# Softmax row normalisers in groups of four tiles, and the weights' maxima two slots apart, in an attention and FFN kernel

## The diff under test

One reciprocal and one scalar_tensor_tensor make the normalisers of the four tiles of a group, in slot 4q + 5, where each tile had a reciprocal and a tensor_scalar in the slot after its own. The powers of two now come from a small table z_up that GpSimd fills at the start, and row_sum and out_scale are laid out by group. In a head the maxima are read back from DRAM in slot 5 (6 before), the scales are made in slot 10 (8), the weights of q and k are scaled and split in slot 11 (9), those of v and o in slot 13 (11), and the next weights are loaded in slot 15 (13).

```diff
--- before.py
+++ after.py
@@ -49,6 +49,7 @@
     NG = H * QT
     GROUPS = NG // 4
     PV_WIDE, PV_NARROW, OUT_WIDE, OUT_NARROW = (6, 7, 8), 9, 9, 10
+    NORMALISERS = 5
     LAST = 4 * (GROUPS - 1) + OUT_NARROW
     LAG_HI = 1
 
@@ -82,6 +83,9 @@
     def blocks(pair):
         return max(pair) + 1
 
+    def place_in_group(g):
+        return 2 * (g % 2) + g % 4 // 2
+
     def pv_count(q, narrow):
         return 2 * q + 1 + narrow
 
@@ -93,7 +97,7 @@
 
     PLAN = {0: ("v", 0), 1: ("v", 1), 2: ("v", 2), 3: ("v", 3), 5: ("k", 0), 7: ("q", 0), 9: ("k", 1), 11: ("q", 1),
             12: ("k", 2), 13: ("q", 2), 14: ("k", 3), 15: ("q", 3)}
-    AMAX_SLOT, MAXIMA_OUT_SLOT, MAXIMA_IN_SLOT, SCALES_SLOT, WQK_SLOT, WVO_SLOT, LOAD_SLOT = 3, 4, 6, 8, 9, 11, 13
+    AMAX_SLOT, MAXIMA_OUT_SLOT, MAXIMA_IN_SLOT, SCALES_SLOT, WQK_SLOT, WVO_SLOT, LOAD_SLOT = 3, 4, 5, 10, 11, 13, 15
     PROLOGUE = [("max", 0, 0), ("spread", 0, 0)] + [(m, c, 0) for c in range(NC) for m in "kq"]
 
     def planned(g):
@@ -217,9 +221,11 @@
         neg_max = sb("neg_max", [P, 2], F32)
         half_max = sb("half_max", [P, 2, 2], F32)
         exp_bias = sb("exp_bias", [P, 2], F32)
-        row_sum = sb("row_sum", [P, 2], F32)
-        row_rec = sb("row_rec", [P, 2], F32)
-        out_scale = sb("out_scale", [P, QT], F32)
+
+        row_sum = sb("row_sum", [P, 2, 4], F32)
+        row_rec = sb("row_rec", [P, 4], F32)
+        z_up = sb("z_up", [P, 4, 4], F32)
+        out_scale = sb("out_scale", [P, 4, 4], F32)
         stats = sb("stats", [P, QT, 6], F32)
         mean_var = sb("mean_var", [P, QT, 2], F32)
         var_eps = sb("var_eps", [P, QT], F32)
@@ -315,6 +321,7 @@
         bias_ready = sem("bias_ready")
         exp_done = sem("exp_done")
         rec_done = sem("rec_done")
+        z_up_ready = sem("z_up_ready")
         out_scale_ready = sem("out_scale_ready")
         p_hi_ready = sem("p_hi_ready")
         p_lo_ready = sem("p_lo_ready")
@@ -494,6 +501,9 @@
             wvo_lo_halves(0)
             wqk_lo_half(1)
             wvo_lo_halves(1)
+            for q in range(4):
+                for narrow, pair in enumerate((wide_pair(q), narrow_pair(q))):
+                    nc.gpsimd.memset(z_up[:, q, 2 * narrow:2 * narrow + 2], 1.0 / z_down(pair)).then_inc(z_up_ready, 1)
 
             def slot(g):
                 if weights_slot(g, WQK_SLOT):
@@ -803,13 +813,13 @@
 
             def exponentials(g):
                 w = (tile_of(g) + 1) * P
-                b0, pp, h3 = s_base(g), par(g), head_of(g) % 3
+                b0, pp, h3, i = s_base(g), par(g), head_of(g) % 3, place_in_group(g)
                 act.wait_ge(bias_ready, g + 1)
                 if exists(g - DEEP):
                     act.wait_ge(p_lo_ready, g - DEEP + 1)
                 nc.scalar.activation(prob[:, row_columns(g)], s_ps[:, :, :].rearrange("p b n -> p (b n)")[:, b0 * BANK:b0 * BANK + w],
                                      ACT.Exp, bias=exp_bias[:, pp:pp + 1], scale=c_score[:, h3:h3 + 1],
-                                     accum_out=row_sum[:, pp:pp + 1]).then_inc(exp_done, 1)
+                                     accum_out=row_sum[:, g // 4 % 2, i:i + 1]).then_inc(exp_done, 1)
 
             def slot(g):
                 if planned(g):
@@ -988,10 +998,10 @@
             def accumulate(q, narrow):
                 count, pair = pv_count(q, narrow), (narrow_pair if narrow else wide_pair)(q)
                 dve.wait_ge(out_full, count)
+                dve.wait_ge(out_scale_ready, q + 1)
                 for i, t in enumerate(pair):
-                    g = 4 * q + narrow + 2 * i
-                    dve.wait_ge(out_scale_ready, g + 1)
-                    v.scalar_tensor_tensor(acc[:, t, :], o_ps[:, i * D:(i + 1) * D], out_scale[:, g % QT:g % QT + 1], acc[:, t, :],
+                    n = 2 * narrow + i
+                    v.scalar_tensor_tensor(acc[:, t, :], o_ps[:, i * D:(i + 1) * D], out_scale[:, q % 4, n:n + 1], acc[:, t, :],
                                            ALU.mult, ALU.add).then_inc(acc_added, 1)
                 if head_of(4 * q) == H - 1:
                     for i, t in enumerate(pair):
@@ -1009,15 +1019,15 @@
                 v.scalar_tensor_tensor(z_lo[:, narrow, :], z_ps[:, 0:2 * P], down, z_hi[:, narrow, :],
                                        ALU.mult, ALU.subtract).then_inc(z_lo_ready, 1)
 
-            def normaliser(g):
-
-                pair = (narrow_pair if g % 2 else wide_pair)(g // 4)
-                dve.wait_ge(exp_done, g + 1)
-                v.reciprocal(row_rec[:, par(g):par(g) + 1], row_sum[:, par(g):par(g) + 1]).then_inc(rec_done, 1)
-                dve.wait_ge(rec_done, g + 1)
-                v.tensor_scalar(out_scale[:, g % QT:g % QT + 1], row_rec[:, par(g):par(g) + 1],
-                                c_out[:, head_of(g) % 3:head_of(g) % 3 + 1], 1.0 / z_down(pair),
-                                ALU.mult, ALU.mult).then_inc(out_scale_ready, 1)
+            def normalisers(q):
+
+                dve.wait_ge(exp_done, 4 * q + 4)
+                v.reciprocal(row_rec[:, :], row_sum[:, q % 2, :]).then_inc(rec_done, 1)
+                dve.wait_ge(rec_done, q + 1)
+                if q == 0:
+                    dve.wait_ge(z_up_ready, 8)
+                v.scalar_tensor_tensor(out_scale[:, q % 4, :], row_rec[:, :], c_out[:, head_of(4 * q) % 3:head_of(4 * q) % 3 + 1],
+                                       z_up[:, q % 4, :], ALU.mult, ALU.mult).then_inc(out_scale_ready, 1)
 
             def slot(g):
                 if exists(g):
@@ -1030,8 +1040,9 @@
                 q, d = (g - OUT_NARROW) // 4, (g - OUT_NARROW) % 4
                 if q >= 0 and d == 0 and q < GROUPS:
                     accumulate(q, 1)
-                if exists(g - LAG_HI):
-                    normaliser(g - LAG_HI)
+                q, d = (g - NORMALISERS) // 4, (g - NORMALISERS) % 4
+                if q >= 0 and d == 0 and q < GROUPS:
+                    normalisers(q)
                 q = (g - PV_WIDE[-1]) // 4
                 if g >= PV_WIDE[-1] and (g - PV_WIDE[-1]) % 4 == 0 and q < GROUPS:
                     z_halves(q, 0)
```

## The program it belongs to

```python
x = x + attn(layernorm(x)); x = x + ffn(layernorm(x))
def attn(x, W_K, W_Q, W_V, W_O):
    k = einsum('ihd,bpd->biph', W_K, x)
    q = einsum('ihd,bpd->biph', W_Q, x)
    v = einsum('ihd,bpd->biph', W_V, x)
    scores = einsum('biph,biqh->biqp', k, q)
    masked = scores * mask - 1e10 * (1.0 - mask)          # mask = tril
    a = softmax(masked / sqrt(128), axis=-1)
    z = einsum('biqp,biph->biqh', a, v)                   # then heads side by side: z_flat
    return einsum('df,bqf->bqd', W_O, z_flat)
def ffn(x, factors, bias):
    return einsum('btd,rde->bte', x, factors) / sqrt(8) + bias
```

## The kernel as it stood

| | |
|---|---|
| time, median of 3 | 1167.68 us (1166.66 to 1167.99) |
| the profiled execution: time, span | 1166.45 us, 1164.6 us |
| TensorE matmul (PE) busy | 1104.6 us, 95% |
| VectorE (DVE) busy | 885.4 us, 76% |
| ScalarE (ACT) busy | 764.1 us, 66% |
| GpSimd (POOL) busy | 645.3 us, 55% |
| mean granted TensorE clock | 0.988 |

### Profiler output for the unedited kernel

The page is one execution under the profiler, slowest core; times in us unless marked ns, Lnnn a source line. Parts: engine busy times, 40 slices in busy tenths (PEclk is TensorE's granted clock), DMA queues, the critical chain, the costliest instruction groups (busy, mean ns, idle before and its releaser), DMA issues.

```text
span 1164.6 us, 23858 instructions
## 1 busy us (share of the span) xinstructions
PE 1104.6 (95%) x8859; PEld 778.4 (67%) x8859; DVE 885.4 (76%) x2233; ACT 764.1 (66%) x1113; POOL 645.3 (55%) x375
## 2 busy tenths in 40 slices
PE   5889989999999999999999999999999999999877
PEld 3457757676676767667676766767676766767656
DVE  6677777777787777878777787877778787777767
ACT  2767666666767666766766667676666767666651
POOL 4445665554656455565645556564655555555552
PEclk8989999999999999999999999999999999999999
DMA  3388789797977879787887878788798878786852
GB/s 131 69 156 157 136 166 166 131 159 133 160 128 142 156 133 154 138 164 123 149 149 134 157 138 160 122 152 145 140 158 139 140 121 153 127 145 131 141 112 81
DMA packets 586915, 162.97 MB, mean 140 GB/s; under 512 B 576560, under 2 KB 582832, under 8 KB 586800
## 3 DMA queue, kind: packets, MB, share of 16 engines
q1 hardware_dynamic: 586800, 161.45, 76.6%
HBM read 16.65 MB, written 2.13 MB: 16 GB/s over the span
## 4 chain that ended last, share of the span: by engine, by line
PE 63%; DVE 15%; ACT 8%; DMA 5%; issue 5%; SPq 3%; POOL 3%; ACTq 0%; DVEq 0%; POOLq 0%
PE m_ps L546 9%; PE m_ps L555 7%; PE s_ps L609 7%; PE s_ps L610 7%; PE s_ps L611 7%; PE z_ps L639 6%; PE z_ps L640 6%; PE z_ps L641 6%; DMA maxima<-weight_maxima 4%; ACT prob L810 3%; DVE half_max L977 3%; ACT p_hi L802 2%; SPq L402 2%; DVE acc L994 2%; PE o_ps L657 2%
## 5 line engine op out<-in xcount | busy, mean ns | idle before, releaser
L479 POOL TENSOR_TENSOR p_lo<-prob,p_hi 128x1280 f16<-128x1280 f32 (+15 forms) x256 | 574.3, 2251 | 476.7 <-ACT p_hi L802 476.7
L810 ACT ACTIVATE prob<-s_ps,exp_bias,c_score 128x1280 f32<-128x1280 f32 (+15 forms) x256 | 322.9, 1261 | 126.6 <-DVE exp_bias L985 126.6
L802 ACT CAST p_hi<-prob 128x1280 f16<-128x1280 f32 (+15 forms) x256 | 280.0, 1094 | 2.1
L609 PE MATMUL s_ps<-k_hi,q_hi 128*128 128x512 f16 (+3 forms) x640 | 223.1, 349 | 9.4 <-ACT prob L810 7.8
L639 PE MATMUL z_ps<-ptw_hi,v_hi 128*128 128x256 f16 x832 | 223.9, 269 | 0.2 <-issue 0.2
L640 PE MATMUL z_ps<-ptw_lo,v_hi 128*128 128x256 f16 x832 | 223.8, 269 | 0.0
L610 PE MATMUL s_ps<-k_lo,q_hi 128*128 128x512 f16 (+3 forms) x640 | 223.1, 349 | 0.0
L611 PE MATMUL s_ps<-k_hi,q_lo 128*128 128x512 f16 (+3 forms) x640 | 220.5, 348 | 0.0
L641 PE MATMUL z_ps<-ptw_hi,v_lo 128*128 128x256 f16 x832 | 220.5, 269 | 0.0
L975 DVE TENSOR_REDUCE half_max<-s_ps 128x1 f32<-128x1024 f32 x128 | 156.1, 1220 | 74.9 <-PE s_ps L611 74.8
L546 PE MATMUL m_ps<-xt,w_hi 128*128 128x512 f16 x480 | 123.2, 379 | 0.0
(11 more groups left out here) (119 smaller groups left out, 1896.7 us busy)
## 6 DMA issues: line engine op xcount, KB each, us to landing
w_raw<-in_weights SPq DMA_DIRECT2D x16, 512.0 KB, 4.4
maxima<-weight_maxima SPq DMA_DIRECT2D x15, 256.0 KB, 3.6
acc<-in_L_attn_x SPq DMA_DIRECT2D x4, 512.0 KB, 6.3
f_part<-in_L_ffn_factors SPq DMA_DIRECT2D x8, 256.0 KB, 3.7
ptw_hi<-p_hi SPq DMA_TRANSPOSE x128, 4.0
ptw_lo<-p_lo SPq DMA_TRANSPOSE x128, 4.0
ptn_hi<-p_hi SPq DMA_TRANSPOSE x128, 3.0
ptn_lo<-p_lo SPq DMA_TRANSPOSE x128, 2.8
```

What stands on the lines that cost most here:

```text
L479: nc.gpsimd.tensor_tensor(out=p_lo[:, at], in0=prob[:, at], in1=p_hi[:, at], op=ALU.subtract).then_inc(p_lo_ready, 1)
L609: mm(s_ps[:, b0 + b, 0:w], q_hi[:, hp, tq], k_hi[:, hp, ks], start=True, stop=False)
L802: nc.scalar.copy(p_hi[:, at], prob[:, at]).then_inc(p_hi_ready, 1)
L810: nc.scalar.activation(prob[:, row_columns(g)], s_ps[:, :, :].rearrange("p b n -> p (b n)")[:, b0 * BANK:b0 * BANK + w], ACT.Exp, bias=exp ...
```

## Expected

TensorE was taken to set the time, busy 804.73 of 820 us in the steady part. 14 heads x 1.28 = 17.9 us at most, less 1 to 2 us, gave about 16.7 us gained: 1151.0 us, range 1147.0 to 1157.0.

## On the chip

New time over old: 1.0032, so close to no change.

The changed kernel takes 1171.85 us (median of 6 runs, 1170.65 to 1172.9) against 1168.04 us before in the same runs: ratio 1.0032, 95% interval 1.0022 to 1.0042. It is slower by 0.3%, where 1.4% less was forecast.

What follows compares the result with a forecast made beforehand.

Steps and rivals of the forecast that it cites:

- the one on the normalisers: Per group, four pairs of 0.15 and 0.21 us become one, saving some 1 us of VectorE, mostly off the path.
- the move of the maxima: Reading maxima in slot 5 removes the DMA wait and TensorE's z_lo stall: 14 heads x 1.28 = 17.9 us at most.
- the new waits: Small new waits in slots 10 to 14, for which 1 to 2 us were taken off the gain.
- The way to the other side: Slot 10 scales and ScalarE work in slots 11, 13 delay a piece 1.5 us per head: 1171; slower had 0.03.

## Review

### Why the prediction was wrong, and where it was right

It forecast 1151.0 us (1147.0 to 1157.0); the kernel took 1171.85 us, 0.3% slower than before.

The kernel walks over slots, 16 in a head, one tile of query rows in each; p_lo is what GpSimd's subtraction in a slot makes, the lo half of the probabilities.

**The main cause.** The normalisers of a group of four tiles are made by one scalar_tensor_tensor that reads two tensors from SBUF, row_rec and the table z_up. Where it comes while GpSimd's p_lo subtraction runs, it ends only with that subtraction: 2.30 us in slot 1 of 15 heads, 2.15 to 3.64 us in three more places, and 0.22 us in the other 46. z_hi stands behind it on VectorE, and TensorE, the engine that sets the time, waited 20.4 us for z_hi against 2.8 us before. With only this instruction replaced by four tensor_scalar, which read one tensor each, the kernel took 1152.02 us, 19.8 us less than the changed kernel in runs against nearly the same time of before (1168.75 and 1168.04 us). With VectorE's program untouched and GpSimd's subtraction cut in two, the instruction of slot 1 fell to 1.08 us and the kernel to 1153.03 us.

The Trainium skill (SBUF — State Buffer, section Who interferes with whom) states that a VectorE instruction with two SBUF inputs contends with a GpSimd instruction that reads SBUF, that the pair of ports they share is an exclusive lock, and that the order of issue decides who blocks. The traces agree for VectorE: both inputs in SBUF and started second, 2.30 us; started 0.09 us ahead of GpSimd's subtraction, 0.22 us; the same operation with one of its inputs in PSUM, 472 to 485 ns in all 256 instances. The instance of 3.64 us started 0.04 us ahead by the records, so they do not settle the order that finely. No run here shows GpSimd held up: where VectorE's instruction was 0.09 us ahead, the subtraction took 3.59 us, as it did in the same place with the four tensor_scalar.

**The step that failed** is the one on the normalisers: that one pair of small instructions in place of four frees VectorE and is harmless. In the forecast's sum the step stood at nothing. It counted instructions, priced the new pair like the old (0.15 and 0.21 us), and did not ask what operands it reads nor what GpSimd does at that moment. Of the grouping by itself, without the hazard, nothing can be measured: with the harmless form the kernel took 1152.02 us, and with one normaliser per tile and only the move, 1153.13 us.

**Right: the move of the maxima.** The forecast gain was 16.7 us from the stall behind the DMA of the maxima. With the slots alone changed the kernel took 1153.13 us against 1168.75 us, 15.6 us less. gmax no longer waits for its DMA, and the scales fit into slot 10 ahead of 2.27 us of idle time.

**Right in direction and place, too small: the new waits.** The forecast took off 1 to 2 us for new waits in slots 10 to 14. What came is a wait of TensorE in slot 10 for the transposes of p_lo, 6.5 us in the whole span with the slots alone changed and 6.7 us in the changed kernel. It stands right behind the output product whose stall is gone: TensorE gets to the next products earlier than the transposes do. So part of the saved stall was given back. The stall that went was 19.2 us, 17.9 us by the forecast; less 6.5 us that leaves 12.7 us, and the profiled executions of the two kernels differ by 12.4 us in span, where the medians differ by 15.6 us. That the median came so near to 16.7 us is in part luck.

**The way to the other side** that the forecast named, weight work of ScalarE in slots 11 and 13 that holds up a piece, gave 1171 us, near the measured time, but for a reason that the run of the move alone refutes: the kernel with the move alone has this work in those slots and is 15.6 us faster than the kernel before.

**The parts don't add.** The move alone gives 15.6 us, the grouping alone costs 51.1 us (1219.85 us), both together cost 3.8 us. The grouping alone meets p_lo in slot 13 too, with 2.99 us; with the move, the weights' work delays p_lo in that slot, and the instruction gets ahead of it. In the last two heads, which have no such work, the long instances of slot 13 are back.

**The last two heads cost more.** Up to the start of head 14 (of 0 to 15) the changed kernel was 2.2 us ahead of the kernel before, by the last matmul of its first tile's scores (990.31 us against 992.49 us): the 19.2 us stall on z_lo gone, less 10.3 us of waits for z_hi and 6.7 us for the transposes up to there. At the last tile's scores it was 5.9 us behind. This stretch took 138.1 us, against 130.0 us before and with the move alone, and 129.3 us with the four tensor_scalar. There the blocked instructions of 2.98, 3.64 and 2.15 us lie. The granted clock of TensorE falls after the wait that the second of them makes. The end of that wait:

```profile
1102.98 0.28 PE L667 MATMUL o_ps<-wo_hi,z_hi 128*128 128x256 f16 x1 [2.00 <-DVE z_hi L1017]
```

Windows of the changed kernel (us; busy us of PE, its weight loads, VectorE, ScalarE and GpSimd; granted clock, DMA share, GB/s):

```profile
1100.00:1110.00 10.00, 8.00 (x54) 5.72 (x52) 8.27 (x21) 4.72 (x7) 2.94 (x2) 0.83 0.82 161
1104.00:1106.00 2.00, 2.00 (x11) 1.43 (x10) 1.93 (x7) 0.78 (x1) 0.00 (x0) 0.50 1.13 209
```

and the kernel before, at the same work:

```profile
1096.00:1106.00 10.00, 9.14 (x75) 6.63 (x72) 7.71 (x27) 6.56 (x10) 4.46 (x2) 1.00 1.07 155
```

The granted clock is 0.50 from 1104 to 1106 us, the lower of its two levels (1.2 and 2.4 GHz), and 1.00 in the window of the kernel before. How much of the loss in these two heads is the clock's was not separated.

### What to carry to other kernels

Before putting a small elementwise instruction on VectorE in front of work that others wait for, look at where its inputs lie and whether GpSimd works on SBUF at that time: with two SBUF inputs it can cost as much as what is left of GpSimd's instruction, here 2.3 us instead of 0.22. Here an immediate in place of a small table avoided it, and shorter GpSimd instructions bounded it. Moving the instruction by about a microsecond was no cure, as GpSimd was busy more than half of the time: put behind z_hi and z_lo, it cost 35 us more.

### What the runs showed that was not expected

- How strongly this depends on the phase: the same instruction had a median of 223 ns over its 64 instances in the changed kernel, 1186 ns with the slots of before, and 1654 ns behind z_hi and z_lo; the times were 1171.85, 1219.85 and 1207.38 us.
- Halving GpSimd's 256 subtractions costs nothing that shows: 1153.03 us with 512 of them, against 1152.02 us with whole ones and one SBUF input for VectorE, each with an interval of 0.15% about its ratio.
